# A feed-forward layer with adapters: where the first group of tokens gets its sums of x, and how its first weights are loaded

## The chip, the cores and the metric

The kernel runs on one core of a Trainium2 chip. Its time is that of one execution on the device, in microseconds; below, the median of several executions. One execution was also recorded by the hardware profiler. TensorE (PE) multiplies matrices into eight PSUM banks; VectorE (DVE), ScalarE (ACT) and GpSimd (POOL) work elementwise; SyncE (SP) issues most transfers. Each engine runs its own list of instructions in order and waits on semaphores.

## The reference

All arrays are float32. There are 8 sequences of 256 tokens, 1024 wide; each sequence has its own adapter (index `itok`, rank 16).

```python
def lora_add(base, inp, A, B):        # per sequence; Ab, Bb: the adapter that lora_indices chooses
    t = jnp.einsum('bri,bni->bnr', Ab, inp)
    return base + jnp.einsum('bor,bnr->bno', Bb, t) * 0.5
gate = lora_add(jnp.einsum('bnh,fh->bnf', x, W_gate), x, A_gate, B_gate)   # F = 2752
up   = lora_add(jnp.einsum('bnh,fh->bnf', x, W_up), x, A_up, B_up)
act  = jax.nn.silu(gate) * up
down = lora_add(jnp.einsum('bnf,hf->bnh', act, W_down), act, A_down, B_down)

gate_logits = jnp.einsum('bsd,ed->bse', down, gate_w)                      # 8 experts, top 2
weights, selected = jax.lax.top_k(gate_logits, 2)
weights = jax.nn.softmax(weights, axis=2)
w_full = jnp.sum(jax.nn.one_hot(selected, 8) * weights[..., None], axis=2)
low = jnp.einsum('bsd,erd->ebsr', down, lora_A)
lora_out = jnp.einsum('ebsr,eor,bse->bso', low, lora_B, w_full)
out = x + jnp.einsum('bsd,od->bso', down, base_w) + base_b + 2.0 * lora_out
```

## The kernel before

**Tiling.** The tokens are worked in two groups (`s`) of 1024, each group in two halves of 512 tokens (`t`). A weight tile is 128 columns of F by all of H; 21 pairs of tiles (gate and up) and a remainder of 64 columns each, gate and up side by side in one tile, make up 2752.

**Precision.** Each float32 operand is split into a high part, rounded by ScalarE (`rnd`), and a low part, the difference, formed by VectorE (`low_part`). A product is then three matmuls, high by high, high by low and low by high (`three`). ScalarE's `hi(n)` and VectorE's `lo(n)` do that for weight operand `n`, in order of `n`, into a ring of six buffers `w`; for x the steps are `x_plain` and `x_sum`.

**Seven products instead of eight.** A pair of tiles by two token halves is a 2 x 2 block product, and is computed with seven products of sums (`A11, A12, S2, S1, S3, S4, A22`). They need x in the blocks B11, B12, B21, B22 (B1x is the first half of H, B2x the second; Bx1 the first half of the tokens, Bx2 the second), and the sums T1 = B12 - B11, T3 = B22 - B12, T2 = B22 - T1, T4 = B21 - T2. Each block has four pieces, kk = 0 to 3, of 128 x 512. The very first pair of the first group uses plain blocks instead (`very_first_pair`), and so needs no T.

**The order of the first group.** TensorE runs `WARM` matmuls on zeros, then `remainder(0)`, `remainder(1)`, `adapters(0)`, `adapters(1)`, `remainder(2)`, `adapters(2)`, `remainder(3)`, `adapters(3)`: operands 0 and 1 are the two halves of the remainder's weights, 2 and 3 the adapters' first matrices for the two token halves. `remainder(kk)` is 12 matmuls: three for B11 and three for B12 with operand 0, then B21 and B22 with operand 1. `adapters(kk)` is 8. Operands 4 to 7 are the first pair's gate and up, each in halves, 24 matmuls each. Between them stand the adapters' small products: `t_lora(0)` behind operand 4, `t_lora(1)` behind operand 5, which needs `r_ready` 1, and the `lora` steps ahead of operand 7, which need `r_ready` 2. These come from ScalarE's `r_high(0, t)`, which waits for `t_lora(t)`, and VectorE's `r_low(0, t)` behind it.

Then comes the second pair with operands 11 to 17 (A11, A12, S2, S1, S3, S4, A22). S2 needs T2's low part, S1 T1's, S3 T3's, A22 T4's. Between S1 and S3 stands `p_down(s, 0)`, the product of the first pair's activations with the adapters' `adn`; it waits for `adn_ready`, which VectorE gives at the end of `adapters_down`. S3 also waits until ScalarE has copied the bank (`rnd(Y[i % 2], ps_a[i % 2][:])`). On ScalarE that copy stands behind `hi(17)` and `hi(18)` and two roundings of `phl`; operand 18's weights go into a buffer that SyncE may fill only when `lo(16)` is done.

Where raw pieces of x lie matters, as buffers are shared: the raw tile of T2, T1 and T4 lies in the slot of its own low part, and the kk = 3 pieces of x lie in `t_tmp`. Nothing plans this order: it is written out by hand for each engine.

## Time and profile before

| | us |
|---|---|
| median of 3 executions | 1598.25 |
| lowest and highest | 1597.79, 1599.18 |
| the profiled execution's own time | 1598.88 |
| its span, first to last instruction | 1597.1 |
| TensorE busy in the span | 1586.0 |
| VectorE, ScalarE, GpSimd busy | 1074.7, 691.8, 143.6 |

The profile gives starts in us from the span's start. In a row of the timeline the first number is the start, the second the time to the end of the last of `xN` instructions, and the bracket tells how long the engine had been idle before and what released it. PE is TensorE's matmuls; a matmul's end is modelled, so that neighbours overlap by some 0.16 us.

### The profile page before, as it was taken

The numbers are of one execution on the slowest core, as the hardware profiler recorded it, in microseconds if no ns is written. First come the engines' busy times: TensorE is split into PE (matmuls) and PEld (weight loads), VectorE is DVE, ScalarE is ACT, GpSimd is POOL, SyncE is SP. The second block draws the span as 40 slices with busy tenths as digits, with TensorE's granted clock in tenths as the row PEclk, the third lists the DMA queues.
The fourth block names the chain that finished last, engine by engine and source line by source line (L and its number), as shares of the span: only waits on it lengthen the run. The fifth ranks groups of instructions, "written<-read, shape, count | busy, mean of one in ns | idle before, by whom it ended". The sixth has DMA issues, their size and how long they took to land.

```text
span 1597.1 us, 19841 instructions
## 1 busy us (share of the span) xinstructions
PE 1586.0 (99%) x6980; PEld 1293.4 (81%) x6980; DVE 1074.7 (67%) x1751; ACT 691.8 (43%) x1226; POOL 143.6 (9%) x241
## 2 busy tenths in 40 slices
PE   8999999999999999999999999999999999999998
PEld 6888888888888888877887888888888888888787
DVE  7866666666668985554649666666666687557773
ACT  6444434443445454342435343443444454454440
POOL 0000000000000232001100000000000000000012
PEclk9999999999999999999999999999999999999999
DMA  6333333333367655445543333333333664334242
GB/s 207 105 111 107 112 112 112 113 111 104 102 218 231 217 178 192 158 160 182 193 158 106 111 106 104 108 113 112 113 112 112 230 206 139 99 119 157 87 132 106
DMA packets 93045, 221.76 MB, mean 139 GB/s; under 512 B 12626, under 2 KB 14802, under 8 KB 92946
## 3 DMA queue, kind: packets, MB, share of 16 engines
q1 hardware_dynamic: 75426, 163.07, 32.0%
q0 software_dynamic: 17520, 57.42, 9.7%
q8 instruction: 56, 0.92, 0.2%
q14 instruction: 43, 0.35, 0.1%
HBM read 171.16 MB, written 49.28 MB: 138 GB/s over the span
## 4 chain that ended last, share of the span: by engine, by line
PE 98%; DVE 1%; DMA 0%; issue 0%; ACT 0%; SPq 0%; POOLq 0%; POOL 0%; DVEq 0%
PE bank L1869 98%; DVE xr L1206 0%; DMA raw<-in_w_stream 0%; DVE w L1206 0%; PE bank L2143 0%; PE bank L2228 0%; DVE b_st L1289 0%; ACT w L783 0%; PE bank L2233 0%; PE bank L2149 0%; SPq L521 0%; DVE x_tile L1405 0%; DVE x_tile L1268 0%; DVE x_tile L1266 0%; DVE phl L1206 0%
## 5 line engine op out<-in xcount | busy, mean ns | idle before, releaser
L1869 PE MATMUL bank<-xr,w 128*128 128x512 f32 x6180 | 1447.1, 390 | 4.0 <-DVE xr L1206 2.0
L1869 PEld LDWEIGHTS bank<-xr,w 128*128 128x128 f32 x6180 | 1160.5, 188 | 253.4 <-issue 2.4
L1206 DVE TENSOR_TENSOR w<-raw,w 128x512 fp32r<-128x512 f32 (+1 forms) x245 | 165.9, 680 | 159.9 <-ACT w L783 159.4
L1206 DVE TENSOR_TENSOR w<-s_tmp,w 128x512 fp32r<-128x512 f32 x170 | 116.6, 688 | 190.4 <-ACT w L783 190.4
L783 ACT ACTIVATE w<-raw 128x512 fp32r<-128x512 f32 (+1 forms) x245 | 151.5, 621 | 208.5 <-PE bank L1869 199.9
L783 ACT ACTIVATE ev<-bank 128x512 f32<-128x512 f32 x139 | 82.0, 596 | 245.4 <-PE bank L1869 245.4
L783 ACT ACTIVATE w<-s_tmp 128x512 fp32r<-128x512 f32 x170 | 106.1, 626 | 127.7 <-PE bank L1869 64.7
L1206 DVE TENSOR_TENSOR xr<-x_tile,xr 128x512 fp32r<-128x512 f32 (+1 forms) x214 | 154.0, 737 | 1.3 <-ACT xr L783 1.2
L783 ACT ACTIVATE xr<-x_tile 128x512 fp32r<-128x512 f32 x220 | 131.3, 617 | 6.1 <-DVE x_tile L1266 2.2
L1206 DVE TENSOR_TENSOR w<-x_tile,w 128x512 fp32r<-128x512 f32 x100 | 74.6, 746 | 77.0 <-ACT w L783 76.1
L783 ACT ACTIVATE w<-x_tile 128x512 fp32r<-128x512 f32 x100 | 63.2, 632 | 140.8 <-PE bank L1869 140.8
L1869 PE MATMUL bank<-r_mv,b_st 128*128 128x512 f32 x208 | 68.9, 390 | 0.0
L1044 ACT ACTIVATE ev<-ev 128x512 f32<-128x512 f32 x40 | 25.3, 632 | 82.9 <-DVE ev L1539 82.9
L1206 DVE TENSOR_TENSOR stage<-ev,stage 128x512 fp32r<-128x512 f32 x84 | 57.2, 685 | 0.0
L783 ACT ACTIVATE stage<-ev 128x512 fp32r<-128x512 f32 x84 | 52.6, 628 | 4.8 <-DVE ev L1469 2.7
L1533 DVE TENSOR_TENSOR ev<-ev,bank 128x512 f32<-128x512 f32 x41 | 28.2, 687 | 28.2 <-PE bank L1869 28.1
L1869 PEld LDWEIGHTS bank<-r_mv,b_st 128*128 128x128 f32 x208 | 39.0, 188 | 8.5 <-DVE r_mv L1450 0.5
L1869 PE MATMUL bank<-stage,adn 128*64 128x512 f32 x168 | 45.4, 392 | 0.0
L701 POOL DMA_DIRECT2D op_d<-ev x20 | 11.0, 549 | 332.6 <-DVE ev L1469 206.0
L714 POOL DMA_DIRECT2D op_d<-t_tmp x60 | 32.4, 540 | 85.5 <-DVE t_tmp L1314 71.0
L783 ACT ACTIVATE b_st<-b_raw 128x512 fp32r<-128x512 f32 (+1 forms) x50 | 33.5, 674 | 4.5 <-DMA b_raw<-in_b_dn 4.5
L709 POOL DMA_DIRECT2D op_d<-ev x20 | 10.8, 540 | 265.1 <-DVE ev L1469 251.2
(177 smaller groups left out, 966.5 us busy)
## 6 DMA issues: line engine op xcount, KB each, us to landing
raw<-in_w_stream SPq DMA_DIRECT2D x109, 512.0 KB, 4.0
x_tile<-op_d SPq DMA_DIRECT2D x140, 256.0 KB, 2.7
op_d<-t_tmp POOLq DMA_DIRECT2D x80, 256.0 KB, 3.0
raw<-in_w_stream SPq DMA_DIRECT2D x72, 256.0 KB, 3.6
op_d<-ev POOLq DMA_DIRECT2D x60, 256.0 KB, 2.3
x_tile<-in_w_stream SPq DMA_DIRECT2D x60, 256.0 KB, 4.1
b_raw<-in_b_gu SPq DMA_DIRECT2D x88, 128.0 KB, 2.6
x_tile<-in_x_t SPq DMA_DIRECT2D x24, 256.0 KB, 6.3
```

The costliest lines, as they stand in the source:

```text
L701: pool.dma_start(op_d[s, fp, A11], X[0]).then_inc(op_stored[A11], 16)
L709: pool.dma_start(op_d[s, fp, A12], X[1]).then_inc(op_stored[A12], 16)
L714: pool.dma_start(op_d[s, fp, ph], t_tmp[:, k - 1]).then_inc(op_stored[ph], 16)
L783: return ae.activation(dst, src, ACT.Copy)
L1044: ae.activation(Y[i % 2], Y[i % 2], ACT.Silu).then_inc(silu_done, 1)
L1206: return ve.tensor_tensor(dst, src, high.bitcast(fp32), ALU.subtract)
L1533: ve.tensor_tensor(Y[i % 2], Y[i % 2], ps_e[:], ALU.add).then_inc(summed, 1)
L1869: return pe.matmul(ps, left, right, start=start, stop=stop, skip_group_check=True)
```

## The change

The remainder's weights come in two transfers of 256 KB instead of one of 512 KB. The first stands ahead of x, with a semaphore for operand 0 (it is `t1_full[0]`, whose later wait is raised by 16). ScalarE and VectorE split operand 0 ahead of x's first pieces. There are 8 warm-up matmuls, not 12.

VectorE forms the sums (`x_sums_first(kk)`, four instructions each) later: set 0 behind operand 3, set 1 behind operand 5, set 2 ahead of `very_first_pair`, set 3 inside it, behind `r_low(0, 0)`. The pieces of kk = 3 move from `t_tmp` to slots of the T2 tile (`x_tile[48 + n]`), so that rounding T2 now waits for all four sets of sums too, and `p_high` for none. The roundings of T2, T1 and T4 move from ahead of `p_high` to between the steps of ScalarE's `very_first_pair`: T2 behind `r_high(0, 0)`, T1 behind operand 11, T3 and T4 behind operand 12. VectorE's low parts of T2 and T1 move behind `r_low(0, 1)`.

```diff
-WARM = 12
+WARM = 8
...
+        rem_first = t1_full[0]
...
-            return x_raw[b][kk] if s > 0 else (x_tmp[:, n], x_tile[32 + n], x_tile[40 + n], t_tmp[:, n])[kk]
+            return x_raw[b][kk] if s > 0 else x_tmp[:, n] if kk == 0 else x_tile[24 + 8 * kk + n]
...
             sp.dma_start(ids[:], idx).then_inc(idx_full, 16)
+            sp.dma_start(raw[:, U_REM, 0:HK * P], w_stream[W_REM, :, 0:HK * P]).then_inc(rem_first, 16)
             x_plains(0, 0, (B11, B12))
-            unit(0, U_REM, w_stream[W_REM])
+            sp.dma_start(raw[:, U_REM, HK * P:], w_stream[W_REM, :, HK * P:]).then_inc(raw_full[U_REM], 16)
             x_plains(0, 0, (B21, B22))
...
+                    elif n == 0:
+                        ae.wait_ge(rem_first, 16)
...
                 if s == 0:
                     ae.wait_ge(t_calc[g], kk + 1)
-                    if g in (T1, T4) and kk == 0:
+                    if g != T3 and kk == 0:
                         ae.wait_ge(t_calc[T4], HK)
...
-                        ae.wait_ge(t1_full[kk], 16)
+                        ae.wait_ge(t1_full[kk], 32 if kk == 0 else 16)
...
             def p_high(s, t):
                 ae.wait_ge(slab_used, s * OPS + O_AGU + t + 1)
-                if s == 0 and t == 1:
-                    ae.wait_ge(t_calc[T4], HK)
-                    ae.wait_ge(x_ready[B22], HK)
...
             warm_silu()
+            hi(0)
             x_plains(0, 0, (B11, B12))
-            hi(0)
             hi(1)
...
-            for g in (T2, T1, T4):
-                for kk in range(HK):
-                    x_sum(0, g, kk)
             p_high(0, 0)
             p_high(0, 1)
...
                 r_high(0, 0)
+                for kk in range(HK):
+                    x_sum(0, T2, kk)
                 r_high(0, 1)
                 hi(O_GU + 7)
+                for kk in range(HK):
+                    x_sum(0, T1, kk)
+                hi(O_GU + 8)
                 ae.wait_ge(slab_used, FIRST_LAST)
-                for kk in range(HK):
-                    x_sum(0, T3, kk)
+                for g in (T3, T4):
+                    for kk in range(HK):
+                        x_sum(0, g, kk)
...
-                for j in range(8, 12):
+                for j in range(9, 12):
                     hi(O_GU + j)
...
+            lo(0)
             x_plains(0, 0, (B11, B12))
-            lo(0)
             lo(1)
             x_plains(0, 0, (B21, B22))
-            x_sums_first(0)
             x_plains(0, 1)
             lo(2)
             lo(3)
-            x_sums_first(1)
+            x_sums_first(0)
             x_plains(0, 2)
-            x_sums_first(2)
             lo(4)
             x_plains(0, 3)
-            x_sums_first(3)
...
             lo(5)
-            x_sum_whole(T2)
+            x_sums_first(1)
             p_low(0, 0)
             p_low(0, 1)
...
             def very_first_pair():
                 r_low(0, 0)
+                x_sums_first(3)
+                r_low(0, 1)
                 calc_s1(0, 1)
                 calc_s2(0, 1)
-                r_low(0, 1)
                 lo(O_GU + 7)
+                x_sum_whole(T2)
+                lo(O_GU + 8)
+                x_sum_whole(T1)
                 calc_s3(0, 1)
+                lo(O_GU + 9)
                 x_sum_whole(T3)
+                lo(O_GU + 10)
+                lo(O_GU + 11)
                 for kk in range(HK):
                     x_sum(0, T4, kk)
-                for j in range(8, 12):
-                    lo(O_GU + j)
                 calc_s4(0, 1)
...
                 else:
-                    x_sum_whole(T1)
+                    x_sums_first(2)
                     very_first_pair()
```

How the instructions stand on two engines, before and after. First VectorE at the start of the program; `w<-raw` are low parts of weights, `xr<-` low parts of x, the four lines with a `t_raw` among them one set of sums. Before:

```order
L1206 TENSOR_TENSOR xr<-x_tmp,xr 128x512 x2
L1206 TENSOR_TENSOR w<-raw,w 128x512 x2
L1206 TENSOR_TENSOR xr<-x_tmp,xr 128x512 x2
L1263 TENSOR_TENSOR x_tile_59<-x_tmp 128x512
L1264 TENSOR_TENSOR t_raw<-x_tmp 128x512
L1266 TENSOR_TENSOR x_tile_63<-x_tmp,x_tile_59 128x512
L1268 TENSOR_TENSOR x_tile_61<-x_tmp,x_tile_63 128x512
L1206 TENSOR_TENSOR xr<-x_tile_58,xr 128x512 x4
L1206 TENSOR_TENSOR w<-raw,w 128x8x32 x4
```

And VectorE at the same place in the changed program:

```order
L1211 TENSOR_TENSOR w<-raw,w 128x512
L1211 TENSOR_TENSOR xr<-x_tmp,xr 128x512 x2
L1211 TENSOR_TENSOR w<-raw,w 128x512
L1211 TENSOR_TENSOR xr<-x_tmp,xr 128x512 x2
L1211 TENSOR_TENSOR xr<-x_tile_58,xr 128x512 x4
L1211 TENSOR_TENSOR w<-raw,w 128x8x32 x4
L1268 TENSOR_TENSOR x_tile_59<-x_tmp 128x512
L1269 TENSOR_TENSOR t_raw<-x_tmp 128x512
L1271 TENSOR_TENSOR x_tile_63<-x_tmp,x_tile_59 128x512
L1273 TENSOR_TENSOR x_tile_61<-x_tmp,x_tile_63 128x512
```

Operand 0 is split first, and the first set of sums moved behind the low parts of kk = 1 and the adapters' operands (`128x8x32`).

Second, VectorE around the adapters' steps `r_low` (`r_mv<-`). The low parts of T2, T1 and T3 are the lines of `128x2048`, those of T4 the line from `x_tile_61`; `s_tmp` are sums of weights. Before:

```order
L1206 TENSOR_TENSOR xr<-x_tile_59,xr 128x2048
L1450 SCALAR_TENSOR_TENSOR r_mv<-r_mv,kept_sb,bank 64x256 x4
L1231 TENSOR_TENSOR s_tmp<-raw 128x512
L1237 TENSOR_TENSOR s_tmp<-s_tmp,raw 128x512
L1450 SCALAR_TENSOR_TENSOR r_mv<-r_mv,kept_sb,bank 64x256 x4
L1206 TENSOR_TENSOR w<-raw,w 128x512
L1242 TENSOR_TENSOR s_tmp<-raw 128x512
L1206 TENSOR_TENSOR xr<-t_raw,xr 128x2048
L1206 TENSOR_TENSOR xr<-x_tile_61,xr 128x512 x4
L1206 TENSOR_TENSOR w<-raw,w 128x512
L1206 TENSOR_TENSOR w<-s_tmp,w 128x512 x3
L1249 TENSOR_TENSOR s_tmp<-raw,s_tmp 128x512
```

VectorE at that place in the changed program, from the fourth set of sums on:

```order
L1273 TENSOR_TENSOR x_tile_61<-x_tile_62,x_tile_63 128x512
L1455 SCALAR_TENSOR_TENSOR r_mv<-r_mv,kept_sb,bank 64x256 x4
L1236 TENSOR_TENSOR s_tmp<-raw 128x512
L1242 TENSOR_TENSOR s_tmp<-s_tmp,raw 128x512
L1211 TENSOR_TENSOR w<-raw,w 128x512
L1211 TENSOR_TENSOR xr<-x_tile_63,xr 128x2048
L1211 TENSOR_TENSOR w<-raw,w 128x512
L1211 TENSOR_TENSOR xr<-x_tile_59,xr 128x2048
L1247 TENSOR_TENSOR s_tmp<-raw 128x512
L1211 TENSOR_TENSOR w<-s_tmp,w 128x512
L1211 TENSOR_TENSOR xr<-t_raw,xr 128x2048
L1211 TENSOR_TENSOR w<-s_tmp,w 128x512 x2
```

Behind these stand the four low parts of T4 and the last sum of weights (`calc_s4`), and then the same list as before. The two lines of 128x2048 for T2 and T1, which stood ahead of the first `r_low`, stand behind the second.

Third, ScalarE at the same place, where `r_mv<-bank` are the two `r_high` and the `xr<-` lines the roundings of T2 (`x_tile_63`), T1 (`x_tile_59`), T4 (`x_tile_61`) and T3 (`t_raw`). Before:

```order
L783 ACTIVATE xr<-x_tile_63 128x512 x4
L783 ACTIVATE xr<-x_tile_59 128x512 x4
L783 ACTIVATE xr<-x_tile_61 128x512 x4
L783 ACTIVATE phl<-bank 128x512
L783 ACTIVATE phl_70<-bank 128x512
L783 ACTIVATE w<-raw 128x512
L783 ACTIVATE b_st<-b_raw 128x2x256 x2
L783 ACTIVATE w<-raw 128x512
L783 ACTIVATE r_mv<-bank 64x256 x8
L783 ACTIVATE w<-raw 128x512
L783 ACTIVATE xr<-t_raw 128x512 x4
```

And ScalarE in the changed program, from operand 7 on:

```order
L786 ACTIVATE w<-raw 128x512
L786 ACTIVATE r_mv<-bank 64x256 x4
L786 ACTIVATE xr<-x_tile_63 128x512 x4
L786 ACTIVATE r_mv<-bank 64x256 x4
L786 ACTIVATE w<-raw 128x512
L786 ACTIVATE xr<-x_tile_59 128x512 x4
L786 ACTIVATE w<-raw 128x512
L786 ACTIVATE xr<-t_raw 128x512 x4
L786 ACTIVATE xr<-x_tile_61 128x512 x4
```

The two `r_high` stood in one row; now the four roundings of T2 stand between them.

## Rows read from the trace of the kernel before

**Rows 1.** The page: busy time and share of the span of each engine.
```profile
PE 1586.0 (99%) x6980; PEld 1293.4 (81%) x6980; DVE 1074.7 (67%) x1751; ACT 691.8 (43%) x1226; POOL 143.6 (9%) x241
```
**Rows 2.** What TensorE waited for, 0 to 80 us: total, times, longest.
```profile
PE bank L1869 <- DVE xr L1206: 2.0, 1, 2.0
PE bank L1869 <- DVE w L1206: 1.3, 1, 1.3
```
**Rows 3.** TensorE's timeline: start, length, instruction, count, idle before.
```profile
2.60 5.49 PE L1869 MATMUL bank<-r_mv 128*128 128x512 f32 x12 [2.60 <-POOL r_mv L751]
9.37 3.02 PE L1869 MATMUL bank<-xr,w 128*128 128x512 f32 x12 [1.28 <-DVE w L1206]
14.41 22.72 PE L1869 MATMUL bank<-xr,w 128*128 128x512 f32 x92 [2.02 <-DVE xr L1206]
36.97 1.07 PE L1869 MATMUL bank<-phl,cgu 128*128 128x512 f32 x4
37.88 5.60 PE L1869 MATMUL bank<-xr,w 128*128 128x512 f32 x24
...
49.72 0.61 PE L1869 MATMUL bank<-r_mv,b_st 128*128 128x512 f32 x2
...
68.08 1.08 PE L1869 MATMUL bank<-stage,adn 128*64 128x512 f32 x4
69.00 5.62 PE L1869 MATMUL bank<-xr,w 128*128 128x512 f32 x24
```
**Rows 4.** Busy time by stretch: engines, PEclk, DMA share, GB/s.
```profile
0.00:66.88 66.88, 60.98 (x248) 49.19 (x249) 54.03 (x88) 40.48 (x79) 2.69 (x6) 0.97 0.48 154
8.00:12.40 4.40, 3.11 (x13) 2.17 (x12) 3.77 (x7) 4.37 (x8) 0.00 (x0) 1.00 0.95 346
14.40:18.20 3.80, 3.79 (x10) 3.01 (x11) 3.80 (x9) 2.75 (x5) 0.00 (x0) 0.55 1.02 355
```
**Rows 5.** ScalarE's timeline.
```profile
3.86 0.63 ACT L783 ACTIVATE xr<-x_tmp 128x512 fp32r<-128x512 f32 x1 [1.08 <-DMA x_tmp<-in_x_t]
4.76 0.63 ACT L783 ACTIVATE xr<-x_tmp 128x512 fp32r<-128x512 f32 x1 [0.27 <-DMA x_tmp<-in_x_t]
...
13.28 1.34 ACT L783 ACTIVATE w<-raw 128x256 fp32r<-128x256 f32 x4 [0.72 <-DMA raw<-in_a_gu]
...
16.22 1.93 ACT L783 ACTIVATE xr<-x_tile 128x512 fp32r<-128x512 f32 x3 [0.91 <-DMA x_tile<-in_x_t]
...
38.12 1.55 ACT L783 ACTIVATE r_mv<-bank 64x256 fp32r<-64x256 f32 x4 [0.29 <-issue]
...
49.92 2.20 ACT L783 ACTIVATE xr<-t_raw 128x512 fp32r<-128x512 f32 x4 [3.23 <-PE bank L1869]
...
66.51 0.63 ACT L783 ACTIVATE w<-raw 128x512 fp32r<-128x512 f32 x1 [0.79 <-DMA raw<-in_w_stream]
...
68.09 0.57 ACT L783 ACTIVATE ev<-bank 128x512 f32<-128x512 f32 x1
```
**Rows 6.** VectorE's timeline.
```profile
11.04 0.68 DVE L1263 TENSOR_TENSOR x_tile<-x_tmp 128x512 f32<-128x512 f32 x1
...
13.58 2.49 DVE L1206 TENSOR_TENSOR xr<-x_tile,xr 128x512 fp32r<-128x512 f32 x4
...
46.06 1.97 DVE L1450 SCALAR_TENSOR_TENSOR r_mv<-r_mv,kept_sb,bank 64x256 fp32r<-64x256 f32 x4 [1.35 <-ACT r_mv L783]
...
52.21 2.29 DVE L1206 TENSOR_TENSOR xr<-t_raw,xr 128x2048 fp32r<-128x2048 f32 x1 [2.85 <-issue]
...
59.24 0.68 DVE L1249 TENSOR_TENSOR s_tmp<-raw,s_tmp 128x512 f32<-128x512 f32 x1
...
65.06 1.82 DVE L1206 TENSOR_TENSOR adn<-raw,adn 128x352 fp32r<-128x352 f32 x4
```
**Rows 7.** SyncE's issues of weights.
```profile
2.03 0.43 SPq L473 DMA_DIRECT2D raw<-in_w_stream  x1
...
61.87 0.34 SPq L473 DMA_DIRECT2D raw<-in_w_stream  x1
```

## The prediction, made before the changed kernel had run

> **What bounds the kernel now.** Read the engine shares first: TensorE is busy for 99% of the span [rows 1]. Then read its waits in the first 80 us. Beyond the start of the warm-up matmuls there are two, both for VectorE: 1.3 us for the remainder's first weights, 2.0 us for a piece of x [rows 2]. From 14.41 us on TensorE never stops in that stretch [rows 3]. The kernel is a stream of matmuls that began late, so an edit of the start is worth what it takes off the wait before the stream, less every wait that it puts into the stream. Two prices are needed. A matmul at full clock: from 37.88 to 49.72 lie 24 + 4 + 24 of them, 11.84 / 52 = 0.228 us each [rows 3]. And the clock: after the 2.0 us pause the granted clock of 14.40 to 18.20 averages 0.55, where 8.00 to 12.40 had 1.00 [rows 4]. That is about 3.4 us at the lower of its two levels (1.2 GHz against 2.4), at most (1 - 0.55) x 3.8 = 1.7 us of work.
>
> Call E the moment at which TensorE starts the first adapter product behind operand 4: 36.97 in this trace [rows 3]. I work out how E moves, and then what in the stream hangs on E.
>
> **Up to E: a gain of 3.7 us.** The half of the remainder's weights now stands first in SyncE's queue, 256 KB like the piece of x that stood there and was rounded at 3.86; x's first piece takes the second place, 4.76 [rows 5]. With 0.63 us of ScalarE and 0.69 of VectorE behind it, the first real matmul can start at about 6.1 instead of 9.37. Four warm-ups fewer (12 took 5.49 us, so 8 take 3.7 and end at 6.3 [rows 3]) cost nothing: they end as the operands arrive. What follows is bound by transfers: B21 and B22 come at about 8 to 9 us as before, the pieces of kk = 1 at ScalarE by 12.6, so TensorE is through remainder(0) and remainder(1), 24 matmuls, by 13.5 to 14. In the trace only 12 were done at 14.41, since VectorE formed four sums (11.04 to 13.58) ahead of the lows of kk = 1 [rows 6]; these sums now come behind operand 3.
>
> Next is the adapters' table. It is rounded at 13.28 [rows 5]; one issue more on SyncE, 0.43 us [rows 7], puts it 0 to 0.4 us later. VectorE, free now, follows at 14.0 and finishes operand 2 at 14.7 and 3 at 15.4, where before it had them at 16.7 and 17.4. TensorE starts adapters(0) at 14.7 with 80 matmuls left before E: 80 x 0.228 = 18.2, so E = 32.9 if nothing else waits. The pieces of kk = 2 do a little: four sums (2.5 us) stand ahead of them on VectorE, whose lows start at 17.9 and run 0.60 apart to 20.4; ScalarE had the last at 18.15 [rows 5]. TensorE is through with the 16 adapter matmuls at 18.3, ends remainder(2) at 21.3, and 52 matmuls later E = 33.1. With half of SyncE's delay I take E = 33.3; the gain is 36.97 - 33.3 = 3.7 us. Bounds: 32.9, and 35.0 if the clock falls here too.
>
> **Behind E: what hangs on it.** Times are now counted from E; the trace has TensorE take operand 7's lora steps at 49.72 - 36.97 = 12.75. ScalarE's r_high of token half 0 starts at 38.12, so at 1.15, and takes 1.55 [rows 5]; VectorE's r_low takes 1.97 [rows 6]: 4.7. Up to here nothing changes, as VectorE has by then (33.3 + 2.6) just finished its third set of sums.
> From here on the order is new. VectorE forms the fourth set, 2.6: 7.35. ScalarE, which waits for that set, rounds T2 in four steps; four such took 2.20 [rows 5]: 9.6. Only then r_high of half 1, 1.55: 11.15, and r_low, 1.97: 13.15. In the trace this r_low ended at 48.03, so at 11.06. TensorE wants it at 12.75 and waits 0.4 us. That is small, but VectorE stood idle for 3.8 us (7.35 to 11.18) with all its displaced work still ahead: two sums of the next pair's weights, the lows of operands 11 to 15, a third sum, the lows of T2, T1 and T3 in one instruction each, and the four lows of T4. Eight of 0.60 and 0.2 for a dependence make 5.0; three of 2.29, which start 2.2 apart, make 6.6 [rows 6]; four of 0.60 make 2.4. Together 14.05, so calc_s4 starts at 27.2. In the trace it starts at 59.24, at 22.3. **It is 4.95 us later against E**, and what stands behind it in VectorE's queue is the same as before, without a gap.
>
> Who waits for that? Two things in the second pair. The adapters' low halves ended at 65.06 + 1.82 = 66.88 while p_down came at 68.08 [rows 3, 6]: a lead of 1.2 us. And ScalarE copies Y out of the bank (68.09 to 68.66) before S3 can start at 69.00 [rows 3, 5]: a lead of 0.34. This copy stands behind operand 18, which waits for a transfer (66.51) that SyncE issues at 61.87, when VectorE has finished operand 16 [rows 5, 7]; so it moves by the whole 4.95 as well. TensorE therefore comes to p_down at 31.5, waits until 34.85, about 3.3 us, and S3 then waits for the copy until 36.7. The trace has S3 at 69.00 - 36.97 = 32.03. S3 is **4.65 us later against E**: the 0.4 above is in it.
>
> A pause of 3.3 us, then one of about 0.9, is longer than the one behind which the clock fell [rows 3, 4]. I price this at 1.3 us: between nothing and the 1.7 of [rows 4], nearer to the upper end, less the part of the slow stretch in which TensorE waits anyway. Were the pause and S3's wait to keep the clock low for a second such stretch, it would be 3.4.
>
> Below S3 I see no further wait. The next tile's load follows VectorE's operand 17 and keeps nearly its distance to S3, and p_down of later pairs has had idle VectorE time ahead of it.
>
> **The sum**, against the profiled execution's own 1598.88 us (span 1597.1): - 3.7 + 4.65 + 1.3 = + 2.3, **1601.2 us**. The median of the runs shown is 1598.25, 0.6 below that execution; I leave the sum where it is, which is + 0.18% of the median. A measurement of this kernel can tell about 0.2%, 3.2 us, from no change.
>
> **A rule that speaks against the change.** [Rows 4] show the fall behind the pause of 2.0 us, and full clock behind that of 1.3 us which ended at 9.37. The Trainium skill, "TensorE: Matmul & The Clock Gate", section "HAM oscillation — how this bites in real kernels", says that bursts of matmuls with waits for data between them lose the clock and start again at the low level. By that rule the early stretch, now bursts of three matmuls with waits between and about 1 us of pause ahead of the adapters, would run slow; it is rival 1. By the rows alone it would not, and that is what the sum uses.
>
> **Rivals.**
> 1. *The clock falls early too.* Place: the pause between remainder(1) and adapters(0), 0.7 to 1.6 us, and the bursts ahead of it. For it: full clock was lost at 14.8 after a pause not much longer. Against: TensorE is busy for more than half of that time. Price: up to 1.7 more, E = 35.0, and since the later chain is tied to E nothing of it is hidden. 1602.9, slower by 0.29%. It decides from about 1 us of slow clock on.
> 2. *The early gain is smaller.* If the second half of the remainder's weights or kk = 1 land later because of one issue more and smaller transfers, E moves by that, up to losing all of the 3.7: 1598.9 + 4.65 + 1.3 = 1604.9. Against: the bytes and their order are the same, and TensorE has a pause of about 1 us before the adapters to hide it.
> 3. *VectorE's chain is not what TensorE waits for* (the side of faster). Place: p_down and S3 of the second pair; the 4.95 would have to be absorbed. Then only the 0.4 us stands against the 3.7: 1598.9 - 3.7 + 0.4 = 1595.6, and with the early pause cheaper still, 1595. It decides from the point at which VectorE is through with the adapters' lows by 31.1 behind E. For it: VectorE is idle for some 6 us before E in the new order as well. Against: the total. Up to that point VectorE has 54.0 us of work in both orders [rows 4]; it now idles 7 us before 14.0, 2.6 us for the constants, 3.8 us behind the fourth sums and some 0.6 in small gaps. That ends at 68.0, where TensorE comes at 64.8.
> 4. *The change does not start earlier at all*, because ScalarE's wait for the first half is met late. I give this no chance of its own; it is the far end of rival 2.
>
> **Chances.** Forecast 0.55, rival 1 0.25, rival 2 0.12, rival 3 0.08. The forecast's own spread is about 1.3 us either way (transfers 0.4, clock 0 to 1.7, some thirty steps of 0.60 read to 0.02) and a third of it lies above 3.2 us. So slower by over 0.2%: 0.55 x 0.3 + 0.25 x 0.75 + 0.12 x 0.8 = 0.45; faster by over 0.2%: half of rival 3 and a little, 0.06; within 0.2%: 0.49. Range: 1598.0, which takes in a full VectorE slack of 1.2 and no fall of the clock, to 1604.5, which takes in rival 1 and most of rival 2.
>
> **What would show it.** First real matmul at 6 to 6.5 us; adapters(0) at 14.7 to 15.2; E at 33 to 33.6 with clock 1.00 from 8 to 33 us. A wait of about 0.4 us before operand 7's lora steps, put down to VectorE's r_mv. A wait of 3 to 3.5 us before stage<-adn, put down to VectorE's adn; then one of under 1 us for ScalarE's copy, and a granted clock below 1 within the few us behind. VectorE idle for nearly 4 us before the second r_low. The forecast is wrong if there is no wait at the adapters' product, or if E is above 34.

## The result: the median is 2.9 us later, by 0.18%

| | before | changed |
|---|---|---|
| median of 13 runs | 1599.18 us | 1602.06 us |
| lowest, highest | 1597.79, 1600.55 | 1600.79, 1604.29 |
| profiled execution (span) | 1598.88 (1597.1) | 1602.43 (1600.7) |

The ratio is 1.0018, with a 95% interval of 1.0009 to 1.0026. The forecast was 1601.2 against a profiled execution of 1598.88, with a range of 1598.0 to 1604.5. The total came out near it, but one step of the working was wrong. Tenths of a microsecond decide here, so I follow TensorE's timeline of the changed kernel row by row (start and length in us, engine, line, instruction, output and inputs, tile, shape, count, and in brackets the idle time ahead and what ended it). These rows answer to [rows 3].

```profile
2.60 3.78 PE L1876 MATMUL bank<-r_mv 128*128 128x512 f32 x8 [2.60 <-POOL r_mv L754]
6.76 2.16 PE L1876 MATMUL bank<-xr,w 128*128 128x512 f32 x6 [0.39 <-DVE xr L1211]
9.34 4.37 PE L1876 MATMUL bank<-xr,w 128*128 128x512 f32 x18 [0.41 <-DVE xr L1211]
15.01 18.66 PE L1876 MATMUL bank<-xr,w 128*128 128x512 f32 x80 [1.30 <-DVE w L1211]
33.51 1.07 PE L1876 MATMUL bank<-phl,cgu 128*128 128x512 f32 x4
...
46.82 0.70 PE L1876 MATMUL bank<-r_mv,b_st 128*128 128x512 f32 x2 [0.45 <-issue]
...
54.19 5.60 PE L1876 MATMUL bank<-xr,w 128*128 128x512 f32 x24
62.73 4.52 PE L1876 MATMUL bank<-xr,w 128*128 128x512 f32 x12 [2.93 <-ACT ev L786]
67.08 0.39 PE L1876 MATMUL bank<-r_mv,b_st 128*128 128x512 f32 x1
67.31 2.90 PE L1876 MATMUL bank<-xr,w 128*128 128x512 f32 x12
70.05 1.08 PE L1876 MATMUL bank<-stage,adn 128*64 128x512 f32 x4
70.97 5.62 PE L1876 MATMUL bank<-xr,w 128*128 128x512 f32 x24
```

Read it in three parts.

**Up to E.** E, the first adapter product behind operand 4, is at 33.51, where it was at 36.97 [rows 3]: 3.46 us gained. The adapters begin at 15.01 behind a pause of 1.30, and the 80 matmuls ahead of E run without a gap. Not all of the gain is an earlier start: about 1.7 us of it is the clock that the kernel before lost behind its pause of 2.02 [rows 4] and that stays at 1.00 here.

**From E to S3.** S3 of the second pair starts at 70.97, so at E + 37.46. Before it was at E + 32.03 [rows 3]. The 5.43 us of difference have three places:
- operand 7's lora steps: E + 13.31 against E + 12.75, 0.56 later, with the idle 0.45 of the row at 46.82;
- S2, the row at 62.73: E + 29.22. Before, S2 was the 25th matmul of a group without a gap that the trace has at 56.98 (below), so it stood at 62.42, E + 25.45. It is 3.77 later, 3.21 of it new. Of these, 3.10 are the wait itself: the 24 matmuls at 54.19 would have let S2 start at 59.63;
- from S2 to S3: 8.24 us against 6.58 (62.42 to 69.00), 1.66 more, because the twelve matmuls of S2 took from 62.73 to 67.08 where twelve take 2.72 (65.36 to 68.08 in the trace of before).

These are the rows of the kernel before for S2 and for twelve matmuls at full clock:

```profile
56.98 8.32 PE L1869 MATMUL bank<-xr,w 128*128 128x512 f32 x36
...
65.36 2.88 PE L1869 MATMUL bank<-xr,w 128*128 128x512 f32 x12
```

The last of the three is the clock. The windows of the changed kernel (busy us and count of PE, PEld, DVE, ACT, POOL, then the granted clock, DMA share and GB/s):

```profile
8.00:14.40 6.40, 5.30 (x22) 3.70 (x21) 4.76 (x8) 4.59 (x10) 0.00 (x0) 1.00 0.97 323
14.40:33.50 19.10, 18.49 (x80) 15.05 (x81) 16.31 (x30) 10.59 (x21) 0.00 (x0) 1.00 0.74 234
60.00:70.00 10.00, 7.28 (x25) 5.85 (x26) 9.80 (x18) 7.72 (x16) 0.68 (x1) 0.83 0.28 79
```

The early fall of [rows 4] is gone, and there is a new one at S2, of nearly the same size (1.63 us for 1.7). Through S3 the change costs - 3.46 + 5.43 = + 1.97 us.

**The rest.** The distance between the two traces is 1.93 us at the logits (1507.31 against 1505.38). Then comes a second step of 1.63 us, at a place that the change does not touch. Both traces have 16 tiny matmuls there, the logits. In the changed kernel the group of 60 behind them takes 15.53 us:

```profile
1507.31 1.95 PE L2235 MATMUL bank<-kept_sb,route 16*128 16x8 f32 x16
1509.19 15.53 PE L1876 MATMUL bank<-xr,w 128*128 128x512 f32 x60
...
1509.00:1512.40 3.40, 3.40 (x12) 2.70 (x12) 3.33 (x28) 0.00 (x0) 0.00 (x0) 0.62 0.43 129
```

In the kernel before the same group takes 13.90:

```profile
1505.38 1.95 PE L2228 MATMUL bank<-kept_sb,route 16*128 16x8 f32 x16
1507.26 13.90 PE L1869 MATMUL bank<-xr,w 128*128 128x512 f32 x60
```

So the profiled executions differ by 1.93 + 1.63 = 3.56 us; their spans differ by 3.6.

### The profile page after: what moved, and what is told of

Its sections match the earlier page's. It is cut to its first block, busy times and chain, and to the rows that moved or that the text cites. A ratio compares the mean times of both kernels' runs of the same rounds, so it can differ in the third digit from the quotient of the medians.

```text
span 1600.7 us, 19836 instructions
## 1 busy us (share of the span) xinstructions
PE 1587.5 (99%) x6976; PEld 1293.1 (81%) x6976; DVE 1075.2 (67%) x1751; ACT 692.1 (43%) x1226; POOL 144.5 (9%) x241
## 4 chain that ended last, share of the span: by engine, by line
PE 95%; DVE 2%; issue 0%; ACT 0%; POOLq 0%; POOL 0%; ACTq 0%; DVEq 0%
PE bank L1876 95%; DVE xr L1211 1%; DVE w L1211 0%; DVE r_mv L1455 0%; PE bank L2150 0%; ACT r_mv L786 0%; PE bank L2235 0%; ACT xr L786 0%; DVE b_st L1294 0%; ACT ev L786 0%; PE bank L2240 0%; PE bank L2156 0%; DVE x_tile L1410 0%; ACT w L786 0%; DVE s_tmp L1236 0%
## 5 line engine op out<-in xcount | busy, mean ns | idle before, releaser
L786 ACT ACTIVATE b_st<-b_raw 128x512 fp32r<-128x512 f32 (+1 forms) x50 | 33.5, 674 | 4.9 <-DMA b_raw<-in_b_dn 4.9
```

The costliest lines, as they stand in the source:

```text
L786: return ae.activation(dst, src, ACT.Copy)
```

## Where the engine really waited

The forecast had TensorE wait at the adapters' product (3.3 us). There is no wait there; the row at 70.05 follows the one at 67.31 directly. The chain on VectorE and ScalarE is nevertheless the forecast one. VectorE in the changed kernel:

```profile
36.25 1.96 DVE L1455 SCALAR_TENSOR_TENSOR r_mv<-r_mv,kept_sb,bank 64x256 fp32r<-64x256 f32 x4 [0.34 <-ACT r_mv L786]
...
44.75 1.97 DVE L1455 SCALAR_TENSOR_TENSOR r_mv<-r_mv,kept_sb,bank 64x256 fp32r<-64x256 f32 x4 [3.89 <-ACT r_mv L786]
...
60.78 0.68 DVE L1254 TENSOR_TENSOR s_tmp<-raw,s_tmp 128x512 f32<-128x512 f32 x1
...
66.60 1.82 DVE L1211 TENSOR_TENSOR adn<-raw,adn 128x352 fp32r<-128x352 f32 x4
```

The second r_low ends at 46.72, E + 13.21 (forecast 13.15). calc_s4 starts at E + 27.27 (27.2). The adapters' lows end at 68.42, E + 34.91 (34.85). ScalarE in the same stretch:

```profile
40.95 2.19 ACT L786 ACTIVATE xr<-x_tile 128x512 fp32r<-128x512 f32 x4 [4.73 <-DVE x_tile L1271]
43.17 1.55 ACT L786 ACTIVATE r_mv<-bank 64x256 fp32r<-64x256 f32 x4
...
61.56 0.63 ACT L786 ACTIVATE w<-s_tmp 128x512 fp32r<-128x512 f32 x1 [6.38 <-DVE s_tmp L1254]
62.09 0.58 ACT L786 ACTIVATE ev<-bank 128x512 f32<-128x512 f32 x1
...
67.98 0.63 ACT L786 ACTIVATE w<-raw 128x512 fp32r<-128x512 f32 x1 [0.72 <-DMA raw<-in_w_stream]
...
69.56 0.58 ACT L786 ACTIVATE ev<-bank 128x512 f32<-128x512 f32 x1
```

The rows at 61.56 and 62.09 are the place. Operand 16's high half is made of what calc_s4 writes, so ScalarE waits 6.38 us for it. Behind it in ScalarE's queue stands the copy of X out of its bank, and the call of S2 begins with a wait for just that copy (pe.wait_ge(copied, 3 * n + 1)). The copy ends at 62.67 and S2 starts at 62.73. In the trace of before the copy was at 60.55 to 61.13 with S2 due at 62.42:

```profile
60.01 0.63 ACT L783 ACTIVATE w<-s_tmp 128x512 fp32r<-128x512 f32 x1 [2.52 <-DVE s_tmp L1249]
60.55 0.58 ACT L783 ACTIVATE ev<-bank 128x512 f32<-128x512 f32 x1
```

The lead was 1.29 us, hardly more than the 1.2 that I had reckoned for p_down, and S2 comes 5.7 us ahead of p_down. The copy now ends at E + 29.16, where it was at E + 24.16: 5.00 late. Less the lead of 1.29 that is 3.71, and S2 is 3.77 late. (A row's idle time is about 0.2 us less than the delay of the start, as 2.93 against 3.10 here, since the modelled end of a matmul lies behind the point at which the next could have begun.) Having waited there, TensorE comes to p_down at 70.05, after the adapters' lows were done (68.42), and to S3 at 70.97, after the copy of Y, which ends at 70.14 (the row at 69.56).

## The experiments

All kernels compute the whole output and differ from the changed kernel or from the one before by the lines shown. Each was compared with the kernel before on the same chip; ratios are to that. The comparisons come from three chips, on which the kernel before had medians of 1599.12 (e1, e2, e3, e5), 1599.63 (e4, e6, e8, e9) and 1599.53 (e10, e11, e12), so two experiments are best compared by their ratios.

**e1: the second r_high ahead of T2's roundings.** Does ScalarE's wait for the fourth sums set the late chain?

```diff
                 r_high(0, 0)
+                r_high(0, 1)
                 for kk in range(HK):
                     x_sum(0, T2, kk)
-                r_high(0, 1)
```

> The changed kernel with one edit: ScalarE's second r_high stands ahead of T2's four roundings instead of behind them. Theory (the displaced VectorE work, made later by its idle 3.9 us between the fourth sums and the second r_low, holds back calc_s4, and with it ScalarE's copy of the bank that S2 waits for): r_high ends at E + 9.0 instead of 11.2, r_low at 11.0, calc_s4 starts 2.2 us earlier against E (25.1 instead of 27.3), the wait before operand 7's lora steps (0.45) is gone, the wait before S2 falls from 2.9 to 0.7 us, and no clock fall follows it. 0.45 + 2.2 + 1.8 to 2.0: about 4.5 us faster than the changed kernel, 1597.5 and so about 1.7 us below the kernel before. Rival (the wait before S2 comes from something else than VectorE's queue, such as the transfers): the wait stays near 2.9 and only 0.45 is gained, 1601.6.

Median 1600.46, ratio 1.0008 (0.9999 to 1.0017). The wait for operand 7 is gone, but the rest of the expectation was missed: S2 still waits 3.00.

```profile
42.41 1.97 DVE L1455 SCALAR_TENSOR_TENSOR r_mv<-r_mv,kept_sb,bank 64x256 fp32r<-64x256 f32 x4 [1.68 <-ACT r_mv L786]
...
53.55 0.69 DVE L1211 TENSOR_TENSOR w<-s_tmp,w 128x512 fp32r<-128x512 f32 x1 [1.45 <-ACT w L786]
...
59.98 0.68 DVE L1254 TENSOR_TENSOR s_tmp<-raw,s_tmp 128x512 f32<-128x512 f32 x1
61.92 4.61 PE L1876 MATMUL bank<-xr,w 128*128 128x512 f32 x12 [3.00 <-ACT ev L786]
```

VectorE's r_low came 2.2 us earlier against E (9.04 instead of 11.24), but calc_s4 only 0.66 (E + 26.61, with E = 33.37). ScalarE works from 40.83 to 54.57 without a gap, and VectorE waits 1.45 us for operand 13's high half out of it. The wait moved from one place of the chain to another. Undoing the one wait that is seen gives back little, because a second stands close behind it.

**e2: the lows of T4 behind those of the adapters.** Is it VectorE's total ahead of calc_s4?

```diff
-                for kk in range(HK):
-                    x_sum(0, T4, kk)
                 calc_s4(0, 1)
...
                         adapters_down(s)
                         lo(op + 1)
+                        if s == 0:
+                            for kk in range(HK):
+                                x_sum(0, T4, kk)
```

> The changed kernel with one edit: VectorE forms T4's four low parts behind the adapters' low parts and operand 17 instead of ahead of calc_s4. Theory (what counts is how much VectorE work stands ahead of calc_s4): calc_s4 starts at E + 24.9 instead of 27.3, the wait before S2 falls from 2.9 to 0.5 us, p_down finds its operands 2.4 us earlier, the clock stays; the wait of 0.45 before operand 7's lora steps stays. 2.4 + 1.8 to 2.0 = about 4.3 us faster than the changed kernel, 1597.8. Rival (VectorE's order does not matter, S2 waits for ScalarE's own queue): wait unchanged, 1602.

Median 1599.28, ratio 1.0003 (0.9994 to 1.0012): 2.8 us below the changed kernel. TensorE (waits from E on):

```profile
46.87 0.71 PE L1877 MATMUL bank<-r_mv,b_st 128*128 128x512 f32 x2 [1.02 <-issue]
...
60.37 3.01 PE L1877 MATMUL bank<-xr,w 128*128 128x512 f32 x12 [0.55 <-ACT ev L786]
...
67.92 5.78 PE L1877 MATMUL bank<-xr,w 128*128 128x512 f32 x24 [0.62 <-ACT ev L786]
...
74.91 3.02 PE L1877 MATMUL bank<-xr,w 128*128 128x512 f32 x12 [0.99 <-ACT ev L786]
```

The expectation of 1597.8 was missed by 1.5 us, although its step at S2 came as expected. S2's wait falls from 2.93 to 0.55 for 2.4 us of VectorE's work moved out of its way, and the clock of 60 to 70 is 1.00. S3 is at 67.92, 3.05 earlier. (E is 33.00, and VectorE's sums are not ahead by as much, hence the 1.02 at operand 7.) The moved work is not free where it now stands: A22 waits 0.99 more. (A22 is the group of twelve at 74.91, the product behind S3.)

**e3: the copy of X ahead of operand 16's high half.** Is it the place in ScalarE's queue?

```diff
-                    hi(op)
+                    if s + i > 1:
+                        hi(op)
...
                     rnd(X[i % 2], ps_a[i % 2][:]).then_inc(copied, 1)
+                    if s + i == 1:
+                        hi(op)
```

> The changed kernel with one edit: for the second pair ScalarE copies the bank (X) ahead of rounding operand 16 instead of behind it, so the copy no longer waits for calc_s4. This is the step that the prediction left out. Theory: S2 starts without a wait at about E + 26.1; the pause then appears further on: S1 waits for VectorE's first two products behind calc_s4 (ready at about 29.3, wanted at 28.9, 0.4 us), and p_down for the adapters' low parts, which are ready at E + 34.9 and wanted at about 32: a wait of 2.6 to 3 us put down to adn, then up to 0.9 for the copy of Y. That is where the prediction had put the pause. Time within 1.5 us of the changed kernel's, 1602 +- 1.5. Rival (the copy's place alone was the cost): no wait at p_down, 2.9 us and the clock's 1.9 are gained, 1597.3.

Median 1601.15, ratio 1.0011 (1.0002 to 1.0020). S2 starts without a wait, and the stop breaks up over the next three things that hang on the same chain:

```profile
64.22 0.50 PE L1879 MATMUL bank<-r_mv,b_st 128*128 128x512 f32 x1 [1.59 <-DVE b_st L1297]
...
68.54 1.11 PE L1879 MATMUL bank<-stage,adn 128*64 128x512 f32 x4 [1.06 <-issue]
70.45 5.75 PE L1879 MATMUL bank<-xr,w 128*128 128x512 f32 x24 [0.80 <-ACT ev L786]
```

1.59 + 1.06 + 0.80 = 3.45 us. The time and, nearly, the places are those expected; the split is not (0.4 was expected ahead of S1 and 2.6 to 3 at p_down). The wait of p_down ends with VectorE's adapters' lows (68.43 in this trace), as the prediction had it. So this kernel shows that the predicted pause exists, hidden behind S2's in the changed one. The clock stays at 1.00 from 60 to 70, and S3 is at E + 36.82 against 37.46.

**e5: the sums of x moved, the start as before.**

```diff
-WARM = 8
+WARM = 12
...
-            sp.dma_start(raw[:, U_REM, 0:HK * P], w_stream[W_REM, :, 0:HK * P]).then_inc(rem_first, 16)
             x_plains(0, 0, (B11, B12))
-            sp.dma_start(raw[:, U_REM, HK * P:], w_stream[W_REM, :, HK * P:]).then_inc(raw_full[U_REM], 16)
+            unit(0, U_REM, w_stream[W_REM])
```

Its waits for the first half and the order of the two first roundings on ScalarE and VectorE are those of before as well.

> The changed kernel without its new start: the remainder's weights come in one transfer behind x's first two pieces, 12 warm-ups, operand 0 split behind x's first pieces, as in the kernel before; the moved sums and roundings stay. Theory (the start is worth nothing, since TensorE waits for the adapters' table anyway; the gain up to E comes from the moved sums alone): first real matmul at 9.4, remainder(1) done at about 14.1, adapters(0) at 14.7 to 15.0, E at 33.3 to 33.7 as in the changed kernel, the same two waits behind it; time equal to the changed kernel's within 0.7 us. Rival (the early first half is what moves E): E at 35 to 37 and the time 1.5 to 3.5 us above the changed kernel's.

Median 1602.34, ratio 1.0017 (1.0008 to 1.0026), as the changed kernel. S2 waits 2.93 again. E is 34.89 in its profile, for a clock of 0.73 from 8.00 to 14.40 behind this:

```profile
9.60 25.45 PE L1872 MATMUL bank<-xr,w 128*128 128x512 f32 x104 [1.98 <-DVE w L1207]
```

All 104 matmuls ahead of E run without a gap. At full clock E would have been between 33.2 (9.60 + 104 x 0.227) and 33.8 (the same 104 took 24.24 in e9, at a clock of 1.00); the changed kernel has 33.51. The two later kernels with the old start and a clock of 1.00, e9 and e11, have E at 33.45 and 33.64. So the gain of the early part comes from the moved sums; the new start adds nothing that these traces show.

**e4: the start alone, the sums where they were.** The same edits as above, the other way, on the kernel before.

> The kernel before with only the new start (weights of the remainder in two halves, 8 warm-ups, operand 0 split first); sums and roundings where they were. Theory (the start moves the first real matmul but not E, since VectorE's sums and the adapters' table set it): first real matmul at 6.2 to 6.8; VectorE's first set of sums from 9.9 to 12.4, adapters' operands 1.2 us earlier than before at 15.5 to 16.2, kk = 3 lows at about 26.7, so E at 34.7 if the clock stays and up to 36.5 if the pause of about 2.5 us between remainder(0) and remainder(1) drops it. No waits behind E. 0.5 to 2 us faster than before, 1598. Rival (the start carries the whole gain of E): E at 33.5, 1595.7.

Median 1598.38, ratio 0.9991 (0.9982 to 1.0000).

```profile
6.07 0.93 PE L1873 MATMUL bank<-xr,w 128*128 128x512 f32 x3
...
13.15 11.15 PE L1873 MATMUL bank<-xr,w 128*128 128x512 f32 x48 [2.17 <-DVE xr L1210]
24.99 10.26 PE L1873 MATMUL bank<-xr,w 128*128 128x512 f32 x44 [0.69 <-DVE xr L1210]
35.09 1.07 PE L1873 MATMUL bank<-phl,cgu 128*128 128x512 f32 x4
```

TensorE starts 3.3 us earlier and reaches E 1.9 us earlier, at a clock of 1.00; the sums of kk = 0 are in the way at 13.15. Most of the 1.9 is the clock, which cost the kernel before about 1.7 us ahead of E [rows 4] and this execution nothing. Nothing behind E waits by more than 0.5.

**e6: the pause filled.** What does the clock cost, apart from the wait? 24 matmuls of 256 columns, whose result is overwritten, stand ahead of S2's wait.

```diff
+                    if n == 1:
+                        for _ in range(24):
+                            mm(ps_a[0][:, 0:2 * P], cgu[:, 0], cgu[:].rearrange("p a n -> p (a n)"), start=True, stop=True)
                     pe.wait_ge(copied, 3 * n + 1)
```

> The changed kernel with 24 idle matmuls of 256 columns (about 2.7 us at full clock) on constants, into a bank that nobody reads, ahead of S2's wait for ScalarE's copy. It prices the clock's fall alone: the copy comes as late as before. Theory: the pause is filled, the clock stays at 1.00 from 8 to 400 us, S2 starts within 0.3 us of where it did against E (E + 29.2) and runs in 2.9 instead of 4.5 us; 1.6 us faster than the changed kernel, 1600.4. Rival (the clock's fall costs nothing net, since what follows would wait anyway): same time, 1602.

Median 1600.99, ratio 1.0009 (1.0000 to 1.0018), 1.1 below the changed kernel.

```profile
62.88 3.02 PE L1876 MATMUL bank<-xr,w 128*128 128x512 f32 x12
...
70.43 5.72 PE L1876 MATMUL bank<-xr,w 128*128 128x512 f32 x24 [0.63 <-ACT ev L786]
```

S2 starts at E + 29.23, where the changed kernel had 29.22; its twelve matmuls take the usual time and the clock of 60 to 70 is 1.00. But S3 is at E + 36.78 (E is 33.65), only 0.68 earlier than with the fall: TensorE, no longer slow, comes to the copy of Y too early and waits 0.63. So the clock's 1.6 us stood partly beside a wait.

**e8 and e9: an order worked out from the rows.** ScalarE has the second r_high and operand 11's high half ahead of T2's roundings; VectorE has two sums of weights (calc_s1, calc_s2) ahead of the second r_low, T3's lows ahead of operand 13's, and T4's lows behind add_gate of the second pair. e9 is the same with the old start.

```diff
                 r_high(0, 0)
-                for kk in range(HK):
-                    x_sum(0, T2, kk)
                 r_high(0, 1)
                 hi(O_GU + 7)
+                for kk in range(HK):
+                    x_sum(0, T2, kk)
...
-                r_low(0, 1)
                 calc_s1(0, 1)
                 calc_s2(0, 1)
+                r_low(0, 1)
...
+                x_sum_whole(T3)
                 lo(O_GU + 9)
-                x_sum_whole(T3)
...
                     add_gate(s, i)
+                    if s + i == 1:
+                        for kk in range(HK):
+                            x_sum(0, T4, kk)
                     if not last_pair:
                         calc_s2(s, i + 1)
```

> The changed kernel with its sums where they are and the steps behind them in another order: ScalarE takes the second r_high and operand 11 ahead of T2's roundings; VectorE forms the first two sums of the next pair's weights ahead of the second r_low, T3's low part ahead of operand 13 (which has to wait for operand 7 anyway, 1.45 us in the run with r_high first), and T4's four low parts behind add_gate of the second pair, where A22 needs them 1.5 to 2 us later. Theory (both pauses and the clock's fall come from the order behind E, and the gain up to E is real): E at 33.0 to 33.6, calc_s4 starts at E + 22.2, no wait of TensorE over 0.2 us between 16 and 400 us, clock 1.00 there; S3 at E + 32.0. That is 3.5 us below the profile of the kernel before and 5.5 below the changed kernel's: 1595.6 +- 1, ratio to before 0.9978. Rival (something gives the early gain back in any order, as VectorE's total work up to S3 is the same): waits of 2 us or more turn up at S3, A22 or the operands of the third pair, and the time stays above 1598.

> The same order of steps as in the run above with the order behind E changed, but with the old start: one transfer of 512 KB, 12 warm-ups, operand 0 behind x's first pieces. Theory (the start is worth nothing but the chance of a clock fall): E at 33.4 to 34.9, no waits behind it, 1595.6 to 1597; within 1 us of the run with the new start. Rival: 2 us or more slower than with the new start.

Medians 1598.71 (0.9993, 0.9983 to 1.0002) and 1597.69 (0.9993, 0.9984 to 1.0002). For e8 that is 3.1 us above what was expected, and on the side of its rival, which had named A22; e9 is 0.7 above its range. In e8 calc_s4 starts at 55.53, E + 21.99, and S3 at E + 31.97, which is even the 32.03 of before: all of the 5.43 is gone. What is left is one new wait, at A22:

```profile
71.21 0.69 DVE L1242 TENSOR_TENSOR s_tmp<-s_tmp,raw 128x512 f32<-128x512 f32 x1
...
71.99 0.63 ACT L786 ACTIVATE w<-s_tmp 128x512 fp32r<-128x512 f32 x1 [2.44 <-DVE s_tmp L1242]
72.52 0.58 ACT L786 ACTIVATE ev<-bank 128x512 f32<-128x512 f32 x1
73.16 3.06 PE L1877 MATMUL bank<-xr,w 128*128 128x512 f32 x12 [1.80 <-ACT ev L786]
```

It is the mechanism of S2 once more: T4's lows (2.5 us) delay a sum of weights on VectorE, ScalarE waits for the sum, and a copy out of a bank stands behind that.

**e10, e11, e12: T4's lows one instruction later.** They now stand behind the sum that A22's copy hangs on. e11 has the old start, e12 12 warm-ups in place of 8.

```diff
                     add_gate(s, i)
-                    if s + i == 1:
-                        for kk in range(HK):
-                            x_sum(0, T4, kk)
                     if not last_pair:
                         calc_s2(s, i + 1)
+                    if s + i == 1:
+                        for kk in range(HK):
+                            x_sum(0, T4, kk)
```

> As the run with the steps in another order, but T4's low parts stand one instruction later, behind calc_s2 of the third pair. There TensorE waited 1.8 us at A22 for ScalarE's copy, which stood behind the rounding of that sum (s_tmp ready at 71.9 with the lows ahead of it, 69.5 without). Theory: that copy ends by about E + 37.1, the wait at A22 is gone (or under 0.3 us), S3 at E + 32.0 and A22 at E + 37.7; 1.8 us less: median 1597.0, ratio to the kernel before 0.998. Rival (VectorE's work has no slack left in the third pair): a wait of 1.5 us or more shows at a later product and the median stays at 1598.5.

> The same with the old start (one transfer of 512 KB, 12 warm-ups, operand 0 behind x's first pieces). Theory: the start is worth nothing in E when the clock stays, and up to 1.5 us in the executions in which the pause before 9.4 us drops the clock: 1596.5 to 1598, within 1 us of the run with the new start. Rival: the new start carries 2 us or more.

> The same with the new start and 12 warm-ups instead of 8. The warm-ups then end at 7.7 to 8.1, where the first operands are ready at 6.2 to 6.8. Theory: the six first matmuls are delayed by up to 1.5 us, but B21 is ready only at 9.0 to 9.6, so E stays at 33.0 to 34 and the time within 0.5 us of the run with 8. Rival (fewer warm-ups lose or win clock in the early stretch): the granted clock of 8 to 20 us differs from 1.00 and the medians differ by more than 1 us.

| | median | ratio to before (95%) |
|---|---|---|
| e10 | 1595.73 us | 0.9975 (0.9965 to 0.9985) |
| e11, old start | 1597.29 us | 0.9987 (0.9978 to 0.9996) |
| e12, 12 warm-ups | 1596.40 us | 0.9979 (0.9970 to 0.9988) |

Expected were 1597.0 for e10, 1596.5 to 1598 for e11, and for e12 a time within 0.5 us of e10's: e10 came out 1.3 us lower, and e12 lies 0.7 us from it. e10 is 3.8 us faster than the kernel before (1599.53 in that comparison) and 6.3 below the changed one. The wait at A22 is gone: it starts at 73.19, E + 37.66, where before it was at 74.69, E + 37.72. So far all that E gains is kept. Behind it a part is lost after all: from E to the logits e10, e11 and e12 take 0.9, 1.1 and 1.4 us more than the kernel before, and one piece of that is a wait of the third pair's S2 for its copy, here in e10:

```profile
82.50 3.01 PE L1877 MATMUL bank<-xr,w 128*128 128x512 f32 x12 [0.53 <-ACT ev L786]
```

The profiled execution of e10 was the slowest of its nine (1599.92), and it shows a part of the reason. The pause ahead of the adapters was 1.95 and the clock of 14.40 to 20.00 was 0.70:

```profile
15.65 20.04 PE L1877 MATMUL bank<-xr,w 128*128 128x512 f32 x80 [1.95 <-DVE w L1211]
...
14.40:20.00 5.60, 4.35 (x12) 3.45 (x13) 5.13 (x11) 4.31 (x10) 0.00 (x0) 0.70 0.95 331
```

The 80 matmuls took 20.04 instead of 18.66, and E was 35.53. That is rival 1 of the prediction, in one execution of another kernel. It was rare in that kernel: the mean granted clock of this execution is 0.997, and the other eight have 0.998 to 1.000.

## Why the prediction was right or wrong

**Up to E: right in size.** 3.46 gained against 3.7 forecast, E 33.51 against 33.3. The first real matmul was at 6.76, not 6.1, since x's first piece reached ScalarE at 5.26, not 4.76; little of that is left at 15.01 (forecast 14.7), since the adapters wait for VectorE's lows of their table, which ScalarE rounded at 13.44. The clock of 8 to 33.5 is 1.00, as forecast. The share of the two halves I had not separated. By e5, e9 and e11 the start gives nothing on top of the sums: E in the kernels with the moved sums, where the clock stays up, is 33.0 to 33.7 with the new start and 33.45 and 33.64 with the old (e9, e11).

**Operand 7: right.** Forecast 0.4, measured 0.45 idle and 0.56 of delay.

**The chain to calc_s4 and to the adapters' lows: right to 0.07 us.** Adding VectorE's rows in their new order gave E + 27.2 and E + 34.85; the trace has 27.27 and 34.91.

**Who waits for the chain: wrong.** The prediction had set itself the sign "The forecast is wrong if there is no wait at the adapters' product", and there was none. The failed step is "Two things in the second pair", the adapters' product and the copy of Y. There is a third, earlier than both: the copy of X, behind operand 16's high half, on which S2 waits. It had to be found in the code, as TensorE never waited there in the trace of before, where its lead was 1.29 us. The forecast signs "a wait of 3 to 3.5 us before stage<-adn" and "one of under 1 us for ScalarE's copy" did not come. In their place is one wait of 2.93 at S2. e3, which takes this place away, brings both forecast waits back, at 1.06 and 0.80. The first is smaller than the forecast 3.3 because 1.59 is spent at the b_st step ahead.

**Its size: right in the wait, not in the clock.** I had 4.65 + 1.3 = 5.95 between E and S3; it was 5.43. The leads of the three places (1.29, 1.2, 0.34) belong to one chain that is shifted as a whole. The wait at the last place is the delay less its own lead, whatever was waited for ahead of it. With the clock at full speed, e6 (36.78) and e3 (36.82) have S3 at E + 36.8, and the forecast without the clock was 36.7. So the 4.65 held, although the wait stood elsewhere. That the total came near 1601.2 is still partly luck: of the profiled difference of 3.6 us, 1.63 is a fall of the clock that no term foresaw, while the gain was 0.24 smaller and the cost behind E 0.52 smaller than forecast.

**The clock: the mechanism was right, the price mis-sized.** The fall at S2 took 1.63 us from TensorE, not 1.3, but e6 shows that only 0.68 reaches S3, since part of it lies beside the wait for the copy of Y. The prediction had named this relief and put it too low. The Trainium skill, "TensorE: Matmul & The Clock Gate", section "HAM oscillation — how this bites in real kernels", describes bursts of matmuls with longer waits for data between them, where each burst starts again at the low level. The prediction drew on it for rival 1, and took it too far: in the changed kernel's early stretch the waits are shorter than the bursts behind them (0.41 us ahead of 4.37, 1.30 ahead of 18.66), and the clock stayed at 1.00. The fall in e10's profile came behind one pause of 1.95, and e9 kept 1.00 behind another of 1.95.

**Below S3: right up to the logits at 1507.31 us, then incomplete.** No further wait arose. But the fall at 1509, 1.63 us, was in no term, and it makes the profiled difference 3.6, of which the terms explain 1.97.

**The rivals.** Rival 2 (the early gain smaller) was excluded by E. Rival 3 (VectorE's chain is not what is waited for) was excluded by S2's wait and by e2, where 2.4 us less on the chain take 2.4 off it. Rival 1 is not what the profile of the changed kernel shows. How often it occurs among its other executions stays open; none of the thirteen has a mean granted clock as low as the 0.996 of e5's profile, in which the clock fell early, at S2 and late.

**What stays open.** The median moved by 2.9, the terms give 2.0. The mean granted clock of each execution points at the rest. The changed kernel's executions average 1602.5 us at a clock of 0.997 (seven of thirteen) and 1601.4 at 0.999 (three). Those of the kernel before, in the later comparisons (for the first one its clocks are not on record), average 1600.5 at 0.997 (27 of 91) and 1599.2 at 0.999 (25). So at an equal clock the two differ by 2.0 to 2.2, close to the terms, and what is left of the 2.9 goes with more executions at the lower clocks. Why there are more, no run shows. The late fall is seen in the profiles of seven of the nine kernels with the new start (not in e3 and e8) and in one of the four with the old (e5; not in before, e9, e11). That is one execution for each kernel, too little to tie it to the start. The medians speak both ways: with the new start, e10 is 1.6 below e11, e8 is 1.0 above e9, and the changed kernel is level with e5. The start's own worth is unsettled within about 1.5 us. That e10 beats e11 is thus less certain than that both beat the kernel before.

## What to carry to other kernels

A chain on one engine that gets later is waited for at the first consumer whose lead is smaller than the delay. So list every place at which the bounding engine waits for it, in the order of its own queue, with the lead of each in the trace of before, including copies that only stand behind a delayed instruction in a second engine's queue. Such a wait shows in no list of waits as long as it is met early; it is in the code alone. When displaced work has to go somewhere, put it behind the last sum that a copy hangs on: one instruction's difference took away a wait of 1.8 us (e8 to e10; 2.9 by the ratios) and one of 1.95 (e9 to e11; 1.0 by the ratios).

## What the runs showed of the hardware

- Pauses of TensorE of about 2 us are followed by a lower clock in some cases and not in others: it fell behind 2.02 (before), 1.98 and 2.93 (e5), 1.95 (e10), 2.93 (changed) and 3.00 (e1), and stayed at 1.00 behind 2.17 (e4), 1.95 and 1.72 (e9) and 1.80 (e8). What tells them apart I did not find. The price was 1.63 us at S2, 1.4 in e10 (20.04 against 18.66) and 1.05 in e5, measured against e9.
- The clock also fell where the trace shows no pause, behind the 16 tiny matmuls of 16x8 that take 1.95 us: 0.62 from 1509.00 to 1512.40 in the changed kernel, and 1.63 us lost. In the kernel before, the same rows kept 1.00. The 60 matmuls behind them took 15.50 to 15.54 us in eight of the thirteen profiles and 13.90 in five.
- Splitting the first 512 KB transfer into two cost one issue of 0.4 us on SyncE's queue. x's first piece, now second in that queue, was rounded at 5.26 us; before, the piece in second place was rounded at 4.76 and the first at 3.86 [rows 5].
